# Layer 0: VectorE takes the gate or addition of the previous dense piece ahead of a slot's first maximum

### Which function is being tuned?

```python
# layer 0: x is (4, 512, 256); 32 query heads, 8 key heads, head dimension 8
xn = _layernorm(x)
q, k = rope(xn @ wq.T), rope(xn @ wk.T);  v = xn @ wv.T      # k, v repeated 4 times
scores = einsum('bhtd,bhsd->bhts', q, k) / sqrt(8) + causal_mask
attn = softmax(scores) @ v @ wo.T
h = fwht(xn * SU_ug) / 64                                    # 256 wide
h = silu(h @ W_gate.T * scale_g) * (h @ W_up.T * scale_u)    # 1024 wide
ffn = (fwht(h * SU_dp) / 64) @ W_down.T * scale_d
x = x + attn + ffn
# layer 1: attention with 16 heads, and a mixture of 64 experts, 8 for each token
```

### Which lines change?

VectorE's program of a slot is: normalize, negated maxima of a group of 8 heads, first maximum, gate or addition of the dense piece of the slot before, second and third maximum, and in early slots a piece of the folding of the down weights. The change moves the first maximum behind the gate or addition. The programs of the other engines and all semaphores stay as they are.

```diff
--- before.py
+++ after.py
@@ -757,8 +757,6 @@
                         dve.wait_ge(m_split, n * NP_)
                     V.tensor_scalar(negmaxT[:, :], ps_t[0:HKV * TPB, 0, :], -1.0, None, ALU.mult)\
                      .then_inc(neg_ready, 1)
-                if s < HEADS:
-                    max_unit(s, 0)
                 n, c = ffn_at(s - 1)
                 if n is not None:
                     if c < NI0:
@@ -766,6 +764,7 @@
                     elif c % 2:
                         add(n, (c - NI0) // 2)
                 if s < HEADS:
+                    max_unit(s, 0)
                     max_unit(s, 1)
                     max_unit(s, 2)
                 if FOLDED + s < 10:
```

### Where does the old version spend its time?

How to read it: one execution, slowest core, us unless ns; L and a number is a source line. 1 busy time by engine, 2 the same in 40 slices (tenths; PEclk the granted TensorE clock), 3 DMA queues, 4 the chain that set the end, 5 groups by cost and what they waited for, 6 DMA issues and landing times. The chain is left out here.

```text
span 1126.1 us, 25117 instructions
## 1 busy us (share of the span) xinstructions
PE 1073.2 (95%) x7605; PEld 662.0 (59%) x7606; DVE 703.5 (62%) x2445; ACT 656.2 (58%) x1339; POOL 451.0 (40%) x521
## 2 busy tenths in 40 slices
PE   6889999999999999999889889999999999999998
PEld 3466666666666656564665545555555555555566
DVE  6876666566665666762349846566566656565668
ACT  4325554545555444547444757777877787777741
POOL 4234032223122000000220057777777777777620
PEclk9899999999999999999989979999999999999999
DMA  7501030113111211102111567484657645578387
GB/s 248 113 11 33 12 64 11 33 31 54 33 32 32 44 33 23 23 2 58 38 44 32 148 141 245 149 265 138 191 173 224 206 142 182 179 230 280 105 309 294
DMA packets 81789, 129.66 MB, mean 115 GB/s; under 512 B 32884, under 2 KB 53109, under 8 KB 81142
## 3 DMA queue, kind: packets, MB, share of 16 engines
q1 hardware_dynamic: 61852, 77.13, 24.3%
q0 software_dynamic: 15360, 47.21, 13.2%
q10 hardware_dynamic: 4448, 3.72, 1.1%
HBM read 97.57 MB, written 30.05 MB: 113 GB/s over the span
## 5 line engine op out<-in xcount | busy, mean ns | idle before, releaser
L710 DVE CUSTOM_DVE_ANT_0 a_masked<-a_ps_s,a_mask 128x512 bf16<-128x512 f32 (+3 forms) x512 | 230.3, 487 | 161.5 <-PE a_ps_s L877 159.3
L623 ACT ACTIVATE a_probs<-a_ps_e 128x512 f32<-128x512 f32 (+1 forms) x384 | 187.9, 526 | 119.9 <-PE a_ps_e L898 118.6
L1930 PE MATMUL e_ps_gu<-e_w_gu,e_xT 128*64 x640 | 208.8, 470 | 2.2 <-ACT e_s_gu L1745 1.6
L1930 PE MATMUL e_ps_gu<-e_s_gu,e_xT 128*64 128x352 f32 x640 | 208.8, 470 | 0.0
L188 POOL DMA_INDIRECT yn<-rows,inv x160 | 159.2, 995 | 121.2 <-DVE inv L1456 61.8
L1706 POOL DMA_INDIRECT y<-e_y,dst x160 | 164.5, 1028 | 58.5 <-issue 28.0
L1955 PE MATMUL e_ps_y<-e_w_d,e_hT 88*64 x640 | 151.5, 379 | 0.9 <-DVE e_hT L1822 0.9
L1955 PE MATMUL e_ps_y<-e_s_d,e_hT 88*64 88x256 f32 x640 | 151.5, 379 | 0.0
L895 PE MATMUL a_ps_e<-a_qT,a_kT 75*128 75x512 bf16 (+3 forms) x512 | 140.8, 303 | 2.1 <-ACT a_probs L623 1.6
L877 PE MATMUL a_ps_s<-a_kT,a_qT 72*128 72x512 bf16 (+3 forms) x512 | 132.3, 302 | 4.5 <-DVE a_headmax L710 2.6
L1930 PEld LDWEIGHTS e_ps_gu<-e_w_gu,e_xT 128*64 128x64 f32 x640 | 81.7, 137 | 91.7 <-issue 89.1
(11 more groups left out here) (259 smaller groups left out, 1880.1 us busy)
## 6 DMA issues: line engine op xcount, KB each, us to landing
e_w_gu<-e_gu SPq DMA_DIRECT2D x64, 352.0 KB
e_w_d<-e_down SPq DMA_DIRECT2D x64, 176.0 KB
a_qT<-qk_parts SPq DMA_DIRECT2D x45, 192.0 KB
e_w_gu<-y SPq DMA_DIRECT2D x8, 768.0 KB
qk_parts<-a_stage SPq DMA_DIRECT2D x16, 256.0 KB, 2.6
qkv<-y SPq DMA_DIRECT2D x12, 256.0 KB
e_w_d<-y SPq DMA_DIRECT2D x4, 768.0 KB
yn<-rows,inv POOLq DMA_INDIRECT x160
```

Of the source, the lines that this page charges most:

```text
L623: nc.scalar.activation(probs[:, i % HKV, UCOL[u]:UCOL[u + 1]], ps_e[:, (i * 3 + u) % 2, 0:w], ACT.Exp, scale=SCALE0).then_inc(exp_done, 1)
L710: ins = V.tensor_tensor_reduce(masked[:, n % 2, c:c + w], ps_s[:, n % 2, c:c + w], mask[:, T - w:T], 1.0, -3e38, ALU.add, ALU.max, headmax ...
L1930: ins = nc.tensor.matmul(ps_gu[r * SEG:(r + 1) * SEG, j % 2, 0:2 * INTER1], xT[:, j // 2 % 2, j % 2, k * P + r * SEG:k * P + (r + 1) * SEG ...
```

### What were the times without the change?

| | before |
|---|---|
| time, median of 3 runs | 1122.56 us (1120.76 to 1128.84) |
| span of the profiled execution | 1126.1 us |
| TensorE busy | 1073.2 us (95%) |
| VectorE busy | 703.5 us (62%) |
| ScalarE busy | 656.2 us (58%) |
| GpSimd busy | 451.0 us (40%) |
| TensorE's mean granted clock | 0.984 |

### What was predicted before the run?

TensorE was taken to set the time where attention and the dense layer share layer 0's slots. Losses of 2, 3 and 1 us, with nothing for the additions, summed to +6 us: forecast 1128.5 us, range 1121 to 1136.

### Faster or slower?

The edit hardly moved the run time (+0.46%).

| | before | after |
|---|---|---|
| time, median of 20 runs | 1124.22 us | 1128.66 us |
| lowest to highest | 1119.52 to 1128.84 us | 1124.19 to 1135.57 us |
| ratio of the times | | 1.0046, 95% interval 1.0031 to 1.0061 |
| span of the profiled execution | 1126.1 us | 1126.7 us |
| TensorE busy | 1073.2 us (95%) | 1070.7 us (95%) |

The kernel became slower by 0.46%, some 5.2 us (0.0046 x 1124.22). The two profiled executions differ by 0.6 us only: single executions of one kernel spread over 10 us, so spans are no measure here.

The account below looks back on a forecast made before the run.

Parts of the forecast that it names:

- the slots where tiles are prepared: Layer 0 slots with a projection or transposed tile between third scores and dense matmuls: 0.4 us in about 8, 3 us.
- The main cause: Head of layer 0 slots: the swap delays the first maximum, which TensorE's third scores need before the dense matmuls; +6 us.
- The rival: TensorE's other waits absorb the maximum's delay, 6.8 us of gate waiting vanish, time near 1116 us; no separate chance given.
- the hand-over of 0.06 us: Third scores on TensorE can start no earlier than about 0.06 us behind the end of gate and first maximum.
- The slots without preparation: Layer 0 slots where TensorE waited for the gate, 2 us, and those where wide value matmuls come first, 1 us.
- where TensorE had waited for the gate: 20 layer 0 slots with little other TensorE work: third scores now paid behind the wait, 0.1 us each, 2 us.
- beside wide values: Layer 0 slots where wide value matmuls come first: 0.03 us lost in about 28, 1 us.
- the additions: The 16 additions on VectorE need no tanh and fit into its idle time: no change.

### Why was the prediction right, and where its sum was off?

**The direction and the size were right.** The prediction was +6 us with 74% for a time within 1%; measured were +0.46%, about 5.2 us. That the total came so near is in part luck: the slots where tiles are prepared cost 1.9 us more than forecast, while the other slots cost less and the start, which the sum left out, gained 1.2 us.

**The main cause is as predicted: the swap puts the first maximum between the gate and everything that TensorE does from the third scores on.** Gate and first maximum become ready together and run one behind the other on VectorE, and TensorE's order has the third scores, which need the maximum, ahead of the tile preparation and the dense piece. Before, the maximum came first, and the third scores and the preparation ran while VectorE worked on the gate. After, TensorE waits for the whole pair before the third scores: between 92 and 500 us its matmuls of the third scores wait 7.7 us in all, which was zero before. With the new order from slot 17 on alone the kernel took 1131.64 us against 1125.60 us (ratio 1.0070), and its slots from 17 on were 7.0 us longer. With the new order everywhere but the tile preparation moved ahead of the third scores, so that it fills the wait, the kernel took 1125.06 us (ratio 0.9994). The new order in the first 17 slots alone gave 0.9974; that and 1.0070 multiply to 1.0044, against 1.0046 for the whole change. The rival, that the new delay is absorbed by other waits and the time falls to 1116 us, is ruled out.

**Where the loss is largest was right, its size was too small.** The prediction gave 0.4 us in about 8 slots, 3 us, where a tile's parts or a projection stand between third scores and dense piece. They were 10 slots at 0.49 us, 4.9 us: two for each of the half-batches 1 to 5. The forecast took the 0.41 us by which the pair of gate and first maximum ended later than the scores had run, and left out the hand-over of 0.06 us that it had named itself. With the old order in just these ten slots the kernel took 1122.09 us against 1125.60 us for the kernel before (ratio 0.9981, interval to 1.0004).

**The slots without preparation were about right.** Forecast were 0.1 us where TensorE had waited for the gate and 0.03 us beside wide values, 3 us in all; the slots show about 0.08 and 0.04 us, some 2.4 us. The changed kernel has one loop here: tanh and its hand-over 0.50 us, gate 0.86 us, first maximum and its hand-over 0.75 us, third scores 0.12 us, dense piece and its hand-over 1.98 us, together the 4.21 us from tanh to tanh. In the order before the third scores were not in that loop, and it was 4.13 us; slots with wide values were bound by TensorE, which had no gap between its matmuls there, at 4.17 us. So the 0.04 us of these slots is the step from 4.17 us to the loop's 4.21. The forecast's own figures gave no loss there: the pair's end at 293.67 and the hand-over of 0.06 us leave the scores of 293.76 0.03 us to spare. The 7.2 us for which TensorE had waited on the gate did vanish, and gained nothing, since the dense matmuls had to stand behind the third scores.

The Trainium skill, page "PSUM — Partial Sum Buffer", section "Engine vs sequencer instructions", says that TensorE may load weights ahead while matmuls start and complete in program order. The trace agrees: the dense piece whose gate had been done at 302.69 started its matmuls at 303.48, 0.12 us behind the third scores of 303.36, with its weight load running from 303.42.

**The step that failed: the start was left out, and the additions were said to do nothing.** In slots 0 to 16 no keys are computed until slot 12, so TensorE has little to hide a late gate or addition behind. With the new order in these slots alone the kernel took 1120.22 us against 1125.60 us (ratio 0.9974, 0.9951 to 0.9998), and slots 2 to 17 took 42.05 us instead of 43.26 us. Three waits shrank: TensorE's wait for the last gate of the first half-batch by 0.61 us (0.80 to 0.19 us), its wait of 0.96 us for the first addition, which had held back the next down projection, is gone, and so is one of 0.34 us for a maximum behind the second addition. Against these gains the slots with the gates before them lost 0.7 us, since there the gate delays the first maximum as it does later. Three later additions, in slots where no tile is prepared, gained 0.17 us each as well (from first maximum to first maximum 3.68 us became 3.51).

So the account is +4.9 us in the ten tile slots, +2.4 us in the other slots with a gate from 17 on, -0.5 us at the three later additions and -1.2 us at the start, together +5.6 us; measured were 5.2 us, with an interval of 3.5 to 6.9 us.

What stays open: the kernel with the new order at the start alone is 1.2 us faster by its slots and 2.9 us (0.0026 x 1125.60) by its times, within the interval of 0.2 to 5.5 us; and the kernel with the old order in the ten tile slots is faster than the kernel before by its times, not by its slots. In the profiled executions most of this lies where the change does nothing: the part behind slot 127, where all these kernels run the same program, took 606.6 and 608.1 us in these two and 612.7 us in the kernel before. What shortened it is not shown. The old order with the tile preparation moved ahead was not run, so what that move is worth by itself is open too.

### What carries over to other kernels?

When two pieces on one engine become ready together, the one goes first whose consumer stands first in the next engine's order; the total on the first engine is the same, but only one of the orders lets the next engine work while the second piece runs. A wait that a swap removes (7.2 us here) is worth nothing if the engine that waited is then held by an instruction ahead of it; follow the loop through all engines and see which pieces are in it. And look at the stretch where the other work has not begun: there the better order can be the opposite one, as it was here (-1.2 us in the first 17 slots, +6.8 us afterwards).

### What did the runs show of the hardware?

In six traces the stretches of slots 2 to 17 and 97 to 127 repeat within 0.03 us for either order, while single executions of the kernel before spread from 1120.17 to 1130.04 us in one session. One part of that spread is visible in layer 0: a wait for a load at slot 96 makes two slots take between 4.55 and 6.02 us. Another part goes with TensorE's mean granted clock: the fastest of these executions had 0.995 of full speed, the slowest 0.984, and the ten with the old order in the tile slots had 0.991 on average against 0.988 in the 29 of the kernel before. Whether the clock or something behind it makes the difference is not shown. A stretch of the same slots compared between traces tells a tenth of a microsecond, if its ends are instructions that the change does not move against the rest: between first maxima, one of which the swap moves, the start seemed to gain 1.76 us (slots 3 to 17) instead of 1.21. Two spans do not tell it.

TensorE's busy share was 95% before and after (1073.2 and 1070.7 us), although the wait for the first maximum was new: the share did not show it. The Trainium skill, page "Perfetto Trace Analysis", section "Identifying the Most-Contended Engine", warns that the matmul busy share is no good measure of how close TensorE is to its limit; no run here tests how close it was.
